# A spherical-harmonic tokenizer with one transformer layer: whole-step tables in a ring of three, other store queues, another interleaving

## The chip, the cores and the metric

The kernel runs on the 8 cores of one Trainium2 chip. Each core computes 4 of the 32 sequences and exchanges nothing with the others. The metric is the device time of the slowest core, in microseconds; the kernel before takes 582.67 us (median of 3 runs, 581.22 to 584.25).

## The reference, cut to what matters

```python
coeff = complex(x[..., 0], x[..., 1]) * sqrt_eig          # (32, 256 l, 257 m)
z = einsum('nlm,mlk->nkm', coeff, pct)                    # Legendre sums, 257 tables of 256 x 256
h = irfft(z, n=512, norm='forward')                       # (32, 256 tokens, 512)
h = h + gated_delta_net(layernorm(h))                     # q, k, v projections, 4-tap causal conv, silu,
                                                          # beta, decay; S = S*exp(g); dv = (v - k S)*beta;
                                                          # S += k dv; o = q S; rms norm, silu gate, o_proj
h = h + bitlinear_down(silu(bitlinear_gate(layernorm(h))) * bitlinear_up(layernorm(h)))   # ternary weights, FFN 1408
```

All is float32. The tables (`pct`, 67 MB) are the same for all cores, and each core reads all of them.

## The kernel before, in words

The 256 tokens of a sequence are computed in three blocks: block 0 is latitudes 0 to 63 of all 4 sequences, block 1 latitudes 64 to 127 of all 4, block 2 latitudes 128 to 255. Four units of 256 tokens come from them: unit 0 is block 0, unit 1 is block 1 (both "short"), units 2 and 3 are two sequences each of block 2.

**The Legendre sums** run in 64 steps (stage `L` in the written order; 16, 16 and 32 for the blocks). A step multiplies the scaled coefficients of its orders with 1 MB of table: 32 matmuls of 32 by 128 (L267) into one of two PSUM banks. The table of a step comes as two halves of 512 KB (`Legendre.load`, L244), issued by SyncE into a ring of five buffers; a half's buffer is free when its 16 matmuls are done (semaphore `l_summed`). After two steps (a "pair") ScalarE copies the bank to a stage buffer (L289), of which there are two, and 8 small DMAs (L313, `z_short`) or 4 (L307, `z_long`) store it to DRAM. SyncE issues these stores between its table loads, except for the last two pairs of a block, which ScalarE issues (`copier_stores`).

**A unit begins** when ScalarE at stage `z` has waited for all stores of the block and loaded the unit's orders back (`load_z`): 4 DMAs of 128 KB in runs of 256 bytes for a short unit (L927), one of 512 KB in runs of 4 KB for a long one (L930). TensorE turns them into tokens with the DFT matrix (`dft0`, `dft1`, L668), and then the attention of the unit follows: projections (L637), taps of the convolution, gram matrices (L746), the inverse of a unit triangular matrix (`t0`, `ct`, `tct`) and the output. The inverse starts with its strictly lower part cut by level on GpSimd (L1499), from whose level 0 VectorE takes identity minus the level (L1372); TensorE transposes that (L764, `t0`), ScalarE copies it (L1051), and the levels follow (L789 to L801).

**The weights** are 53 pieces of 256 KB, loaded by GpSimd into a ring of four: 20 pieces of attention weights (stage `a`) split in two float16 parts, and 33 of the FFN (stage `m`), of which 22 are made ternary and 11 are down weights. Two of the 11 have a place of their own (`EARLY_DOWN`, `wd_hi` and `wd_lo`); the other nine lie where the Legendre buffers were, and wait until those are done with (`legendre_over`). The FFN of a unit is 11 `F` stages (L849) and 11 `d` stages (L863).

**The order** is written out by hand in `ORDER`. Each engine walks through the same list and does its own part of each stage, so every engine is in order, and SyncE alone has its own loop.

## Time and profile before

| | |
|---|---|
| median of 3 runs | 582.67 us (581.22 to 584.25) |
| the profiled execution, its own time | 578.98 us |
| its span on core 3, the slowest | 577.2 us (the cores: 565.0 to 577.2) |
| TensorE matmuls busy | 473.2 us, 82% |
| VectorE, ScalarE, GpSimd busy | 338.5, 290.1, 229.9 us |
| DMA | 92.63 MB, mean 160 GB/s |
| table loads | 128 of 512 KB, median 6.7 us from issue to landing |

The page of the profile cuts the span into 40 slices of 14.4 us. Its digits are tenths of a slice in which an engine was busy, or the granted TensorE clock in tenths of full speed:

```profile
PE   0345654686837899999987899999999999999997
...
PEclk9875556697966999979999899999999999999999
DMA  8989996869785979988885202200001000000010
GB/s 236 320 261 324 300 327 208 276 176 348 241 307 143 292 257 335 302 300 292 313 286 188 75 19 56 73 1 3 1 0 37 2 2 1 0 20 19 2 38 36
```

The line of the DMA tells where the tables are loaded, that of PE where TensorE has work without a break. A share of busy time is a mean over stages with different limits, so the stretches are read one by one.

### The profile page before, as it was taken

The page shows a single profiled execution, that of the slowest core. Times are in us where ns is not written, and L with a number is a line of the kernel's source. Part 1 is how long each engine was busy: PE and PEld are TensorE (multiplying, and loading weights), DVE is VectorE, ACT ScalarE, POOL GpSimd, SP SyncE. Part 2 cuts the span into 40 slices and gives each one's busy share as a digit, 9 for nine tenths or more (in the row PEclk, how much of TensorE's full clock was granted, in tenths as well). Part 3 has the DMA queues.
Part 4 walks back from the last instruction along what each step waited for, and adds up shares of the span by engine and source line. Part 5 has one row for each costly group of instructions (what it writes and reads, how often), then busy time and mean ns, then how long its engine had stood idle before and what let it go on. Part 6 is the DMA issues. An engine that isn't in the chain of part 4 may idle for free.

```text
span 577.2 us, 12819 instructions; the slowest of 8 cores (565.0 to 577.2 us)
## 1 busy us (share of the span) xinstructions
PE 473.2 (82%) x4876; PEld 348.6 (60%) x4876; DVE 338.5 (59%) x862; ACT 290.1 (50%) x819; POOL 229.9 (40%) x309
## 2 busy tenths in 40 slices
PE   0345654686837899999987899999999999999997
PEld 0223333464726687568865678778876866666673
DVE  0300002485453988557886869888755577487674
ACT  0001002264517569637785577345665546675672
POOL 2000001211651435624776731821256335464654
PEclk9875556697966999979999899999999999999999
DMA  8989996869785979988885202200001000000010
GB/s 236 320 261 324 300 327 208 276 176 348 241 307 143 292 257 335 302 300 292 313 286 188 75 19 56 73 1 3 1 0 37 2 2 1 0 20 19 2 38 36
DMA packets 34893, 92.63 MB, mean 160 GB/s; under 512 B 9616, under 2 KB 13072, under 8 KB 34704
## 3 DMA queue, kind: packets, MB, share of 16 engines
q1 hardware_dynamic: 24880, 74.64, 39.0%
q0 software_dynamic: 4240, 13.90, 8.0%
q10 hardware_dynamic: 5712, 3.28, 2.4%
q8 instruction: 39, 0.64, 0.4%
q14 instruction: 22, 0.18, 0.1%
HBM read 86.81 MB, written 4.19 MB: 158 GB/s over the span
## 4 chain that ended last, share of the span: by engine, by line
PE 57%; DMA 20%; DVE 7%; ACT 5%; issue 3%; POOL 3%; ACTq 2%; SPq 2%; DVEq 0%
DMA table<-in_table 18%; PE bank L637 16%; PE bank L863 9%; PE bank L849 9%; PE bank L267 4%; PE bank L668 2%; PE bank L746 2%; PE bank L678 2%; DMA z_short<-z_stage 2%; PE bank L801 1%; ACT w_compare L958 1%; PE bank L755 1%; PE bank L799 1%; SPq L313 1%; PE bank L809 1%
## 5 line engine op out<-in xcount | busy, mean ns | idle before, releaser
L267 PE MATMUL bank<-table,x_scaled 128*32 128x128 f32 x2048 | 91.4, 317 | 70.0 <-DMA table<-in_table 68.8
L267 PEld LDWEIGHTS bank<-table,x_scaled 128*32 128x32 f32 x2048 | 59.9, 123 | 95.9 <-DMA table<-in_table 49.4
L1533 POOL DMA_DIRECT2D w_raw<-in_w_all x49 | 27.8, 567 | 193.2 <-DVE wa_lo L1175 109.3
L289 ACT ACTIVATE z_stage<-bank 128x512 f32<-128x512 f32 x32 | 19.1, 596 | 96.5 <-PE bank L267 89.5
L637 PE MATMUL bank<-xt_hi,wa_hi 128*128 128x256 f16 x192 | 53.9, 281 | 0.8 <-DVE xt_lo L1244 0.7
L637 PE MATMUL bank<-xt_lo,wa_hi 128*128 128x256 f16 x192 | 53.8, 280 | 0.0
L637 PE MATMUL bank<-xt_hi,wa_lo 128*128 128x256 f16 x192 | 53.7, 280 | 0.0
L1522 POOL TENSOR_TENSOR w_compare<-w_compare 128x256 f32<-128x256 f32 x33 | 28.1, 850 | 53.8 <-DVE w_compare L1420 53.6
L1550 POOL TENSOR_TENSOR w_compare<-w_compare 128x512 f16<-128x512 f16 x33 | 38.3, 1160 | 19.5 <-DVE w_compare L1189 18.9
L1420 DVE SCALAR_TENSOR_TENSOR w_compare<-bank,w_scale,w_compare 128x256 f32<-128x256 f32 x66 | 28.9, 479 | 24.1 <-ACT w_compare L1103 24.1
L849 PE MATMUL bank<-xt_hi,w_ternary 128*128 128x256 f16 x176 | 39.5, 273 | 1.6 <-DVE wd_lo L1198 1.2
L849 PE MATMUL bank<-xt_lo,w_ternary 128*128 128x256 f16 x176 | 39.5, 273 | 0.0
L958 ACT ACTIVATE w_compare<-w_raw 128x128 f16<-128x128 f32 x132 | 39.0, 304 | 0.8 <-PE bank L724 0.7
L849 PE MATMUL bank<-yt_hi,w_ternary 128*128 128x256 f16 x176 | 39.4, 273 | 0.0
L849 PE MATMUL bank<-yt_lo,w_ternary 128*128 128x256 f16 x176 | 39.4, 272 | 0.0
L1103 ACT ACTIVATE w_compare<-bank,w_scale 128x256 f32<-128x256 f32 x66 | 27.7, 473 | 20.1 <-PE bank L849 19.8
L1420 DVE SCALAR_TENSOR_TENSOR w_raw<-bank,w_scale,w_raw 128x256 f32<-128x256 f32 x66 | 28.8, 479 | 8.4 <-ACT w_raw L1103 8.3
L1103 ACT ACTIVATE w_raw<-bank,w_scale 128x256 f32<-128x256 f32 x66 | 27.8, 476 | 11.9 <-POOL hid_lo L1527 11.7
L1175 DVE SCALAR_TENSOR_TENSOR wa_lo<-w_raw,wa_hi 128x512 f16<-128x512 f32 x16 | 11.0, 702 | 36.7 <-ACT wa_hi L951 36.4
L1522 POOL TENSOR_TENSOR w_raw<-w_raw 128x256 f32<-128x256 f32 x33 | 24.2, 734 | 18.3 <-DVE w_raw L1420 18.3
L863 PE MATMUL bank<-wl_hi,hid_hi 128*128 128x512 f16 x72 | 27.3, 379 | 0.0
L863 PE MATMUL bank<-wl_lo,hid_hi 128*128 128x512 f16 x72 | 27.3, 379 | 0.0
(236 smaller groups left out, 1249.1 us busy)
## 6 DMA issues: line engine op xcount, KB each, us to landing
table<-in_table SPq DMA_DIRECT2D x128, 512.0 KB, 6.7
w_raw<-in_w_all POOLq DMA_DIRECT2D x53, 256.0 KB, 6.3
x_in<-in_x SPq DMA_DIRECT2D x1, 2056.0 KB, 12.1
z_short<-z_stage SPq DMA_DIRECT2D x96, 8.0 KB
z_tok<-z_long ACTq DMA_DIRECT2D x2, 512.0 KB, 3.8
out<-h SPq DMA_DIRECT2D x8, 128.0 KB, 2.4
out<-h SPq DMA_DIRECT2D x4, 256.0 KB, 2.1
z_long<-z_stage SPq DMA_DIRECT2D x56, 16.0 KB
```

What stands on the lines that cost most here:

```text
L267: mm = self.nc.tensor.matmul(out, flat[:, j, m * R:m * R + GROUP], table[:, g, j, :], start=(j == 0), stop=(j == J - 1 and m > 0), tile_po ...
L289: self.nc.scalar.activation(self.staged(pair), source, ACT.Copy).then_inc(self.copied, 1)
L637: mm = nc.tensor.matmul(out_ap, lhs[a](c), rhs[b](c), start=n == 0, stop=n == 3 * chunks - 1)
L668: mm = nc.tensor.matmul(bank(job, u)[:, sl(e * T, T)], chunk(c, e), dft_sb[:, 2 * e + c, :], start=(c == 0), stop=(c == 1))
L849: mm = nc.tensor.matmul(bank(job, r)[:, sl(at * T, T)], wt[:, n, sl(c * P, P)], y[:, c, :], start=not last, stop=last)
L863: mm = nc.tensor.matmul(bank(job, r)[:, :], a[:, (r * FC + f) % FFN_RING, sl(j * P, P)], b, start=(f == 0 and n == 0), stop=(f == FC - 1 a ...
L958: ins = nc.scalar.activation(above[at][:, sl(c * P, P)], raw_of("m", i)[:, sl(c * P, P)], ACT.Abs, accum_out=w_sum[:, at, c:c + 1])
L1103: ins = nc.scalar.activation(acc(kind, f, r, c), bank(job, r)[:, sl(c * T, T)], ACT.Copy, scale=group_scale(f, kind, c))
L1420: ins = nc.vector.scalar_tensor_tensor(part, bank(job, r)[:, sl(c * T, T)], group_scale(f, kind, 2 + c), part, ALU.mult, ALU.add)
L1522: nc.gpsimd.tensor_tensor(first, first, second, ALU.add).then_inc(sems[f"{kind}_sum"], 1)
L1533: pool.dma_start(raw_of(kind, i), w_all[A_PIECES + i if kind == "m" else i]).then_inc(raw_loaded[n % RAW_RING], 16)
L1550: nc.gpsimd.tensor_tensor(tern, tern, below[i % BELOW_RING][:, :], ALU.subtract).then_inc(tern_set, 1)
```

## The change

- A step's table is one load of 1 MB into a ring of three buffers (3 MB, before 2.5 MB), and TensorE waits once a step. The room comes from `EARLY_DOWN`: all 11 down weights now lie where the Legendre buffers were.
- Block 0 (the first of the three) has its stores issued by ScalarE, each pair's ahead of the next pair's copy. Of the last pair of each block ScalarE issues half the stores and SyncE the other half; all others are SyncE's.
- At the end of block 0 SyncE issues no table load until unit 0's orders are loaded back ("tables held").
- The columns of a bank and of the stage are laid out so that a short unit's orders come back with one DMA in runs of 4 KB; the DFT of a short unit then reads its weights (the stationary operand) with a step of two elements.
- Identity minus level 0 is computed by GpSimd, between its level 0 and level 1, and not by VectorE.
- The written order is another one throughout.

```diff
-EARLY_DOWN = 2
...
-T_RING, S_RING = 5, 2
-HALVES = L_STEPS * SLOTS
+T_RING, S_RING = 3, 2
...
-L L L L L L L L setup a L L L L L L L L L a z.0 L m a dft0.0 a dft1.0 a L L nx.0 a L a xt.0 a k0.0 a a a ba.0 L bb.0 k1.0 q0.0 L
...
+L L L L L L setup L L L m m L L L a L m a a L L L a L a a a z.0 a a a m L dft0.0 m dft1.0 L nx.0 a L xt.0 m L ba.0 k0.0 k1.0 L L
...
-        self.table = [sb(f"table{i}", [P, 1024]) for i in range(T_RING)]
+        self.table = [sb(f"table{i}", [P, 2048]) for i in range(T_RING)]
...
-    def load(self, eng, half):
-        if half >= T_RING:
-            eng.wait_ge(self.summed, half - T_RING + 1)
-        eng.dma_start(self.table[half % T_RING][:, :], self.source[half]).then_inc(self.t_loaded[half % T_RING], 16)
+    def load(self, eng, s):
+        if s >= T_RING:
+            eng.wait_ge(self.summed, s - T_RING + 1)
+        eng.dma_start(self.table[s % T_RING][:, :], self.source[s]).then_inc(self.t_loaded[s % T_RING], 16)
...
+        pe.wait_ge(self.t_loaded[s % T_RING], 16 * (s // T_RING + 1))
         for slot in range(SLOTS):
...
-                    col = ((s % 2) * SLOTS + slot) * P
+                    col = (slot * 2 + s % 2 if block < 2 else s % 2 * SLOTS + slot) * P
...
-            mm.then_inc(self.summed, 1)
+        mm.then_inc(self.summed, 1)
...
-        return flat.rearrange("p (e a k) -> p a e k", e=2, k=SHORT)
+        return flat.rearrange("p (a k s) -> p s a k", k=SHORT, s=SLOTS)
...
-    def copier_stores(self, pair):
-        return any(n - 2 <= pair < n for n in PAIRS_TO)
+    def store_by_copier(self, act, pair):
+        if pair + 1 in PAIRS_TO:
+            self.store(act, pair, range(GROUPS // 2))
+        elif self.block(2 * pair) == 0:
+            self.store(act, pair)
+
+    def store_by_loader(self, sp, pair):
+        if pair + 1 in PAIRS_TO:
+            self.store(sp, pair, range(GROUPS // 2, GROUPS))
+        elif self.block(2 * pair):
+            self.store(sp, pair)
...
+        for s in range(L_STEPS + T_RING + 2):
+            pair, odd_step = divmod(s - T_RING - 1, 2)
+            if pair >= 0 and not odd_step and pair + 1 in PAIRS_TO:
+                lg.store_by_loader(sp, pair)
+                if pair + 1 in PAIRS_TO[:1]:
+                    sp.wait_ge(z_loaded[PAIRS_TO.index(pair + 1)], 16)
+            if s < L_STEPS:
+                lg.load(sp, s)
...
+            if pair >= 0 and odd_step and pair + 1 not in PAIRS_TO:
+                lg.store_by_loader(sp, pair)
...
-            pe.wait_ge(z_loaded[u], 64 if is_short(u) else 16)
+            pe.wait_ge(z_loaded[u], 16)
...
-                orders = z_in(u).rearrange("p (t c e x) -> p t c e x", t=TT, c=2, e=2)[:, i]
-                chunk = lambda c, e: orders[:, c, e, :]
+                orders = z_in(u).rearrange("p (t c x e) -> p t c x e", t=TT, c=2, e=2)[:, i]
+                chunk = lambda c, e: orders[:, c, :, e]
...
         def legendre(s):
+            pair = s // 2
             if s % 2:
-                lg.copy(act, s // 2)
-                if lg.copier_stores(s // 2):
-                    lg.store(act, s // 2)
+                if pair and pair not in PAIRS_TO:
+                    lg.store_by_copier(act, pair - 1)
+                lg.copy(act, pair)
+                if pair + 1 in PAIRS_TO:
+                    lg.store_by_copier(act, pair)
...
-                for e in range(2):
-                    for n in range(2):
-                        act.dma_start(dst[:, e, n], src[:, e, n]).then_inc(z_loaded[u], 16)
+                act.dma_start(z_in(u), z[0][u].rearrange("x r k -> x (r k)")).then_inc(z_loaded[u], 16)
...
-            if n == GU_PIECES + EARLY_DOWN:
+            if n == GU_PIECES:
                 legendre_over(act)
...
+                if lv == 0:
+                    if u:
+                        job_filled(pool, "w1", u - 1)
+                    after(pool, "ct", u, 1)
+                    nc.gpsimd.tensor_tensor(inv[:, 1, :, :], ident.unsqueeze(1).to_broadcast([P, TT, P]), ct(0, u),
+                                            ALU.subtract).then_inc(sems["s0"], 1)
```

SyncE's queue up to the end of block 0 reads as follows before (the last two stores of block 0 that it issues; `table` is the ring, `l_summed` counts finished halves, `l_copied` copied pairs).

```order
L244 DMA table<-in_table 128x1024 [waits l_summed] x4
L313 DMA z_short<-z_stage 8x2x128 [waits l_copied]
L313 DMA z_short<-z_stage 8x2x128 x7
L244 DMA table<-in_table 128x1024 [waits l_summed] x4
L313 DMA z_short<-z_stage 8x2x128 [waits l_copied]
L313 DMA z_short<-z_stage 8x2x128 x7
L244 DMA table<-in_table 128x1024 [waits l_summed] x12
```

And now; `l_summed` counts steps, and `z_loaded0` is unit 0's orders.

```order
L242 DMA table<-in_table 128x2048 [waits l_summed] x15
L310 DMA z_short<-z_stage 8x2x128 [waits l_copied]
L310 DMA z_short<-z_stage 8x2x128 x3
L242 DMA table<-in_table 128x2048 [waits l_summed,z_loaded0]
L242 DMA table<-in_table 128x2048 [waits l_summed] x3
```

The stores of block 0's pairs are gone from SyncE's queue but for 4 of the last pair, and the load behind those (step 18) waits for unit 0's orders.

ScalarE's queue at the end of block 1 before: the last copy and stores of the block, unit 1's orders (L927), and only then the copy of unit 0's transposed difference (`inv`).

```order
L289 ACTIVATE z_stage<-bank 128x4x2x64 [waits l_stored1,l_summed]
L313 DMA z_short<-z_stage 8x2x128 [waits l_copied]
L313 DMA z_short<-z_stage 8x2x128 x7
L927 DMA w_tok<-z_short 128x4x64 [waits l_stored1,l_stored0]
L927 DMA w_tok<-z_short 128x4x64 x3
L1051 ACTIVATE inv<-bank 128x256 [waits bank_filled0]
L1012 ACT_TABLE_LOAD
L1012 ACTIVATE ch_v<-ch_v 128x4x256 [waits halo]
L1063 ACTIVATE c_t<-bank 128x64x2 [waits bank_filled1]
```

And now:

```order
L286 ACTIVATE z_stage<-bank 128x2x256 [waits l_stored1,l_summed]
L310 DMA z_short<-z_stage 8x2x128 [waits l_copied]
L310 DMA z_short<-z_stage 8x2x128 x3
L1054 ACTIVATE inv<-bank 128x256 [waits bank_filled1]
L1066 ACTIVATE c_t<-bank 128x64x2 [waits bank_filled2]
L930 DMA w_tok<-z_short 128x1024 [waits l_stored1,l_stored0]
```

The copy of `inv` and the first copy of a level (`c_t`) stand ahead of the load of unit 1's orders, which is one DMA.

GpSimd's queue at unit 0's levels before (`work` and `w_tok` hold the levels):

```order
L1533 DMA w_raw<-in_w_all 128x512 [waits raw_read] x2
L1499 TENSOR_TENSOR work<-nt,masks 128x256 [waits bank_emptied1]
L1499 TENSOR_TENSOR work<-nt,masks 128x256 x3
L1499 TENSOR_TENSOR w_tok<-nt,masks 128x256 x2
L1509 TENSOR_TENSOR corr<-halo,conv_w 128x144 [waits halo,bank_emptied7]
```

And now:

```order
L1535 DMA w_raw<-in_w_all 128x512 [waits w_compared]
L1552 TENSOR_TENSOR w_compare<-w_compare 128x512
L1495 TENSOR_TENSOR work<-nt,masks 128x256 [waits bank_emptied2]
L1501 TENSOR_TENSOR inv<-cst,work 128x256 [waits ct]
L1495 TENSOR_TENSOR work<-nt,masks 128x256 x3
L1495 TENSOR_TENSOR w_tok<-nt,masks 128x256 x2
```

The difference stands between level 0 and the other five.

## Rows read from the trace of the kernel before

**Rows 1.** the slowest core, its span and mean granted clock.

```profile
core 3: 577.2 us, clock 0.905
```

**Rows 2.** busy time by stretch of core 3; columns after the stretch: its length, busy us (instructions) by engine, granted clock, DMA share, GB/s.

```profile
0.00:20.00 20.00, 1.17 (x20) 1.11 (x20) 5.92 (x22) 1.28 (x1) 4.00 (x11) 1.00 0.90 263
20.00:84.00 64.00, 33.55 (x554) 20.20 (x549) 1.18 (x5) 6.14 (x13) 0.55 (x1) 0.60 0.95 304
84.00:106.00 22.00, 8.26 (x120) 6.46 (x112) 9.12 (x24) 5.91 (x18) 5.09 (x7) 0.73 0.70 215
106.00:169.00 63.00, 43.28 (x600) 33.62 (x600) 34.42 (x90) 28.27 (x74) 20.78 (x29) 0.83 0.85 285
169.00:190.00 21.00, 16.05 (x150) 13.76 (x154) 8.29 (x18) 11.54 (x40) 6.64 (x12) 0.67 0.56 164
190.00:312.00 122.00, 113.74 (x1583) 88.08 (x1574) 95.34 (x237) 83.47 (x274) 66.05 (x85) 0.97 0.88 294
312.00:330.00 18.00, 13.42 (x91) 10.38 (x92) 14.26 (x33) 11.65 (x45) 14.02 (x17) 0.91 0.28 78
330.00:577.00 247.00, 243.70 (x1783) 174.98 (x1781) 169.98 (x440) 141.82 (x358) 112.80 (x149) 1.00 0.07 18
```

**Rows 3.** waits in 84 to 313 us: us in total, times, longest.

```profile
PE bank L267 <- DMA table<-in_table: 20.7, 15, 5.1
```

**Rows 4.** order of time, SyncE, block 0: start, us, what.

```profile
57.92 4.25 SPq L313 DMA_DIRECT2D z_short<-z_stage  x8
```

**Rows 5.** order of time, end of block 0.

```profile
78.94 0.60 ACT L289 ACTIVATE z_stage<-bank 128x512 f32<-128x512 f32 x1 [7.20 <-PE bank L267]
79.57 3.94 ACTq L313 DMA_DIRECT2D z_short<-z_stage  x8
...
88.41 2.62 ACTq L927 DMA_DIRECT2D z_tok<-z_short  x4
...
94.78 5.08 PE L668 MATMUL bank<-dft_sb,z_tok 128*128 128x256 f32 x16 [9.62 <-DMA z_tok<-z_short]
...
106.85 1.08 PE L267 MATMUL bank<-table,x_scaled 128*32 128x128 f32 x16 [4.67 <-DMA table<-in_table]
```

**Rows 6.** from issue to landing of unit orders, short units, then long ones.

```profile
DMA to landing us min/median/max: 4.2/4.5/5.6
...
DMA to landing us min/median/max: 3.7/3.8/3.9
```

**Rows 7.** order of time, end of block 1.

```profile
165.90 2.54 POOL L1499 TENSOR_TENSOR work<-nt,masks 128x256 f32<-128x256 f32 x4
166.62 3.36 DVE L1372 TENSOR_TENSOR inv<-cst,work 128x256 f32<-128x256 f32 x1 [1.26 <-POOL work L1499]
...
170.03 0.69 PE L764 MATMUL bank<-cst,inv 128*128 128x128 f32 x2 [5.99 <-DVE inv L1372]
...
172.71 2.57 ACTq L927 DMA_DIRECT2D w_tok<-z_short  x4
175.33 0.39 ACT L1051 ACTIVATE inv<-bank 128x256 f32<-128x256 f32 x1 [10.62 <-issue]
...
175.76 1.11 PE L789 MATMUL bank<-inv,work 128*128 128x64 f32 x4 [2.35 <-ACT inv L1051]
```

**Rows 8.** order of time, after the last table step.

```profile
312.06 0.65 PE L267 MATMUL bank<-table,x_scaled 128*32 128x128 f32 x16 [0.48 <-DMA table<-in_table]
...
314.35 0.58 ACT L289 ACTIVATE z_stage<-bank 128x512 f32<-128x512 f32 x1
...
318.96 0.36 ACTq L930 DMA_DIRECT2D z_tok<-z_long  x1
```

**Rows 9.** the chain in order of time: start, us, what; a gate, a quarter of a gram, an `F`.

```profile
360.76 2.59 PE bank L637 x12
...
364.63 0.89 PE bank L746 x8
...
411.28 1.75 PE bank L849 x16
```

More of the change, by code:

```diff
@@ L295, in stores_of_ring, with store @@
         return 16 * sum(self.stores_of(p) for p in range(i, pairs, S_RING))
-    def store(self, eng, pair):
+    def store(self, eng, pair, groups=range(GROUPS)):
         eng.wait_ge(self.copied, pair + 1)
@@ L302, in store @@
         n = pair - (0, *PAIRS_TO)[block]
-        for g in range(GROUPS):
+        for g in groups:
             if block == 2:
@@ L365, in build @@
         late = lambda n, s, d=F32: sb(n, s, d, side="right")
-        t.update({n: late(n, [P, FC - EARLY_DOWN, PIECE], F16) for n in ("wl_hi", "wl_lo")})
+        t.update({n: late(n, [P, FC, PIECE], F16) for n in ("wl_hi", "wl_lo")})
         k_of[1] = late("ch_k1", [P, DC, SEQS, P])
@@ L456, in down_weights @@
     def down_weights(f):
-        late = f >= EARLY_DOWN
-        return tuple(t[n][:, f - EARLY_DOWN * late, :] for n in (("wl_hi", "wl_lo") if late else ("wd_hi", "wd_lo")))
+        return t["wl_hi"][:, f, :], t["wl_lo"][:, f, :]
     def by_group(ap):
@@ L601, in sync_program @@
         lg.load_last(sp)
-        pair = 0
-        for half in range(HALVES):
-            lg.load(sp, half)
-            if half == T_RING - 1:
+        for s in range(L_STEPS + T_RING + 2):
[6 more added lines that the diff above has]
+                lg.load(sp, s)
+            if s == T_RING - 1:
                 for dst, src in const_srcs:
                     sp.dma_start(dst[:], src).then_inc(const_loaded, 16)
-            if half >= T_RING and (half - T_RING) % (2 * SLOTS) == 2 * SLOTS - 1:
-                if not lg.copier_stores(pair):
-                    lg.store(sp, pair)
-                pair += 1
-        for pair in range(pair, L_PAIRS):
-            if not lg.copier_stores(pair):
-                lg.store(sp, pair)
+            if pair >= 0 and odd_step and pair + 1 not in PAIRS_TO:
+                lg.store_by_loader(sp, pair)
         for stage, r in SCHEDULE:
```

58 lines of the change are left out of this document (24 added, 34 removed).

## The prediction

> **What bounds the kernel now.** I read first the cores, then the stretches, then the waits, then the places in order of time. The slowest core ends at 577.2 us [rows 1], and I follow that one. Its stretches [rows 2] fall in two parts. From 330 us on TensorE is busy 243.7 of 247 us at the full clock and the DMA is nearly idle: that part can only be shortened by taking work out of TensorE, and the change takes none out. Up to 312 us, where the last table step ends, it is the other way round: the DMA's share is 0.95 in 20 to 84, 0.85 in 106 to 169 and 0.88 in 190 to 312, and TensorE is busy a half to nine tenths. So the end is the time of the last table step plus a fixed rest, and the question is how much earlier that step comes.
>
> The DMA's share gives what it left unused before 312 us: 2.0 us in the first 20, 3.2 in 20 to 84, 6.6 in 84 to 106, 9.5 in 106 to 169, 9.2 in 169 to 190 and 14.6 in 190 to 312 (each length times one minus its share), 45 us in all. That is the most that better feeding can win. TensorE gives the other bound. Its waits for tables behind 84 us are only 20.7 us, 15 waits [rows 3]; before that block 0 is the bare stream, in which nothing but table bytes counts. Behind 84 us its idle time is 228 minus 181 = 47 us (busy times of [rows 2]), so more than half is no wait for a table: the two dips at 84 to 106 and 169 to 190.
>
> **The first dip, the end of block 0** [rows 5]. The last copy starts at 78.94, ScalarE issues 8 stores in 3.94 us, waits until 88.41 for them to land, issues four loads in 2.62 us, and the DFT starts at 94.78: 15.8 us in which TensorE has two table steps and then nothing. After it TensorE has the ring's tables and runs dry again, 4.67 us until 106.85. Now: copy 0.6, four stores on each of two queues 2.0 (half of 3.94), landing 4.9 (83.51 to 88.41, kept), one issue 0.4, landing 3.8 (the long units' load has 4 KB runs too, 3.7 to 3.9, against 4.2 to 5.6 for the short ones [rows 6]). That is 11.7, so 4 us less. From both sides: if the held queue lets the stores land at once, up to 8 less; if SyncE's four stores stand behind 2 MB of tables that it issued ahead (2.1 MB at 304 GB/s is 6.9 us instead of 4.9), 2 less. The hold also leaves the DMA without tables from the landing of step 17 to that of step 18's issue; the dip has 6.6 unused microseconds already, since all five buffers were full while TensorE waited, so I count it as the same. I take 4.
>
> **The second dip, the end of block 1** [rows 7]. Two things meet. VectorE's first difference takes 3.36 us beside GpSimd's four level products, and TensorE waits 5.99 us for it. Then ScalarE, which is to copy its transposition, stands at the orders of unit 1 until 172.71 and issues for 2.57 us, so the copy comes at 175.33 though the transposition was ready before 170.8; TensorE waits 2.35 us. In the new order the copy and the first level's copy stand ahead of that load, and GpSimd makes the difference right behind level 0. A product of GpSimd is 0.64 us (2.54 by 4), so the difference is ready about 1.3 us after 165.90 instead of at 169.98: 2.8 us. The copy saves up to 4.5 us more (175.33 minus 170.8). Both are in one chain, 7.3 us; against them stands that the orders of unit 1 are now loaded after two more small stages, about 2 us of a unit that is needed later. I take 5, between 0 (the table stream sets the pace here) and 9.
>
> On this the GPSIMD Engine Reference of the Trainium skill (1. Specifications) says that GpSimd's interfaces to the SBUF are shared with VectorE, with contention for VectorE instructions that have two SBUF inputs. The 3.36 us beside four GpSimd products agree [rows 7]. By that rule GpSimd's extra product could hold up VectorE in its turn, by one product of 0.64 us a unit; the sum by it would be 2.6 us worse over four units at most.
>
> **SyncE's issuing in block 0** [rows 4]. Eight stores take 4.25 us of its queue, and a pair of steps is 2.1 MB, 6.9 us at 304 GB/s [rows 2]. More than half of the queue's time is stores, but ahead of it 2.5 MB are in flight. The share of 0.95 leaves 3.2 us in 64; the stores' move to ScalarE, idle here, wins between 0 and 3.2, I take 1.5. The DMA: Bandwidth & Descriptors page of the Trainium skill (Issuing engines are not separate DMA queues) says that starting DMAs on several engines only saves issue time, as all run on the same 16 engines. By that rule this term has no bandwidth in it, and is 0 where the share is at 1; here the row shows 0.95.
>
> **The weights move forward.** Ahead of stage z.0 there were 2 `a` stages and are now 6 and 4 `m`, so 8 more pieces of 256 KB, 2.1 MB, come in block 0's stream: 6.9 us later at its end, and as much less to load afterwards. While the DMA sets the pace the sum is zero; if TensorE's chains set it behind 106 us it costs up to 6.9. I take 0 and keep the end.
>
> **Ring of three.** 3 MB instead of 2.5 may be loaded ahead while TensorE does something else: 1.7 us more cover at 304 GB/s each time. Against it a dry TensorE waits for a whole MB, 1.7 us more. In 84 to 312 there are 15 such waits. From minus 5 to plus 12 (half of 15 by 1.7); I take 1 us of gain, since the long stages between steps are more in number than the waits.
>
> **After the last table step** [rows 8]. The last step ends at 312.7, its copy comes 1.6 us later behind a weight piece, and the load of unit 2's orders was issued at 318.96 behind FFN work. Now four stores are two on each queue and more attention work (gram of unit 1, two gates) covers the wait. TensorE is idle 4.6 us of 312 to 330; I take 1.5 as gained (0 to 4). What stands behind the last step on TensorE changes: a gram (four runs of 0.89, 3.6), a gate (2.6) and two pieces (0.5) came behind it; two `F` of 1.75 [rows 9], a level and one product (by the sizes of their matmuls about 1.8, an estimate) went ahead. That is 1.4 us more rest. Nine to eleven down pieces behind `legendre_over` are hidden by TensorE's full queue; so is VectorE's relief.
>
> **Strided weights of the DFT.** No row shows such a load. The 16 of a unit take 5.08 us at half clock [rows 5]; doubled it would be 5 us for unit 0 and 4 for unit 1, and nothing at the other end. Other operands of TensorE with steps show no extra time, so I take 0.
>
> **The sum**: 4 + 5 + 1.5 + 0 + 1 + 1.5 minus 1.4 is 11.6 us. The profiled execution took 578.98 us (1.8 outside its span), so 567.4. The median of the runs is 3.7 us above it: 571.1, say 571.
>
> **The rivals.**
> *The floor* (0.14): the order removes most dead time, and the last step comes when the DMA's bytes allow. 25 of the 45 unused us go: 582.7 minus 25 is 558. For it speaks that both dips are dead for TensorE and DMA at once; against it that TensorE is busy 113.7 of 122 us in 190 to 312, so that stretch alone cannot give more than 8.
> *Given back* (0.17): the time won at the dips is waited for at the next tables, since the pace between them is the stream's, and the heavier block 0 shifts everything: 580. For it: 0.95 and 0.88 of DMA share outside the dips [rows 2]; against it: the share in the dips is 0.70 and 0.56, and time there is lost for good.
> *The coarse ring starves TensorE* (0.19, slower than before): the place is each return to a dry ring behind block 0, the hold's first step among them. It decides if steps arrive just in time, that is if most of the 15 waits come dry. Price: 12.7 us for the ring (half of 15 by 1.7), 3 for the hold, less 9 for the dips' gain that stays: 6.7, which makes 589. For it: the 4.67 us wait behind the first dip with steps of half the size [rows 5]; against it: the first load behind the hold finds an empty queue and lands while the DFT runs (5.08 us).
> If the held queue or the single load did nothing (the stores landing no earlier), 4 us of the sum fall away: 575, inside the forecast.
>
> **How the numbers follow.** Forecast 0.50 (567 to 576). What a measurement can tell from no change is 0.5%, 2.9 us. Faster: 0.50, 0.14 and 0.04 of the third case, 0.68; same 0.13; slower 0.19. The range reaches from 560, half into the floor, to 586, half into the starving ring, with the ends of the ring and the weights in it.
>
> **What would show it.** Right: the last table matmul ends near 301 us on the slowest core; the time from block 0's last copy to the DFT is under 13 us; the wait for the first difference is gone; DMA share in block 0 at 0.97 or more; the rest behind the last step is within 2 us of 265. Wrong: table waits behind 84 us above 20.7 us, or an empty DMA after the hold for more than 7 us; a DFT of short units longer than 5.1 us would show the strided weights; a rest longer by more than 3 us would mean that the down pieces are not hidden.

## The result, and the profile after

The changed kernel takes 556.25 us median, against 583.46 for the kernel before on the same chip: a ratio of 0.953, 95% interval 0.949 to 0.957, or some 27 us less. The forecast was 571, range 560 to 586. The direction was right, the size was not: more than twice the gain of 11.6 us, and below the lower end of the range. (Ratios here compare undisturbed executions alone; where a run left too few of them for an interval, I give the times.)

The profiled execution took 556.34 us. Its slowest core is core 6, with busy tenths in 40 slices as before:

```profile
core 6: 554.5 us, clock 0.923
```

```profile
PE   0344545397668899999999999999999999999997
...
PEclk9996565788796979999999999999999999999999
DMA  8999995989977969989893220100100000001011
```

TensorE's row of nines begins with slice 15, as before, and now has no gap until the last slice; before it had sevens and eights in slices 21 to 23. The stretches of core 6, cut at the same events as in [rows 2] (end of block 0, end of block 1, last table step); columns as there:

```profile
0.00:20.00 20.00, 0.00 (x0) 0.00 (x0) 5.91 (x22) 1.28 (x1) 3.97 (x11) 1.00 0.89 266
20.00:85.00 65.00, 33.68 (x564) 26.20 (x564) 9.19 (x22) 11.47 (x46) 7.90 (x10) 0.73 0.97 314
85.00:105.00 20.00, 9.44 (x90) 7.35 (x93) 6.77 (x14) 8.54 (x28) 5.45 (x9) 0.67 0.75 243
105.00:165.00 60.00, 43.85 (x660) 38.08 (x652) 38.59 (x107) 32.57 (x94) 19.70 (x25) 0.83 0.91 279
165.00:182.00 17.00, 13.75 (x148) 11.84 (x149) 6.39 (x16) 5.54 (x24) 11.43 (x17) 0.70 0.83 279
182.00:295.00 113.00, 109.01 (x1544) 86.67 (x1547) 83.81 (x214) 82.51 (x232) 58.44 (x75) 0.97 0.89 304
295.00:310.00 15.00, 15.00 (x107) 11.11 (x99) 10.01 (x25) 8.63 (x36) 9.27 (x12) 1.00 0.32 94
310.00:554.00 244.00, 241.33 (x1781) 174.62 (x1779) 173.04 (x442) 144.35 (x365) 117.91 (x157) 1.00 0.07 20
```

The share column, second from the end, is the main reading: 0.95, 0.70, 0.85, 0.56 and 0.88 have become 0.97, 0.75, 0.91, 0.83 and 0.89. The DMA left 45 us unused before the last table step and now leaves 30. The last step's copy is the second clock:

```profile
294.45 1.08 PE L264 MATMUL bank<-table,x_scaled 128*32 128x128 f32 x32 [0.50 <-DMA table<-in_table]
295.59 0.60 ACT L286 ACTIVATE z_stage<-bank 128x512 f32<-128x512 f32 x1 [0.27 <-PE bank L264]
```

The last table matmul ends at 295.5, where it ended at 312.7: 17.2 us. The rest behind it is 259.0 us (554.5 minus 295.5) where it was 264.5: 5.5 us. Together 22.7, the difference of the two spans. The rest is the steadier clock of the two: over the eight cores it is 263.8 to 265.6 us before and 259.0 to 259.1 now. The 27 us of the comparison are larger because the profiled execution of before was a quick one (578.98 against a median of 583).

The end of block 0 in order of time, to be laid beside [rows 5]:

```profile
85.29 0.62 ACT L286 ACTIVATE z_stage<-bank 128x512 f32<-128x512 f32 x1 [11.09 <-DMA z_short<-z_stage]
85.94 1.43 SPq L310 DMA_DIRECT2D z_short<-z_stage  x4
85.94 1.33 ACTq L310 DMA_DIRECT2D z_short<-z_stage  x4
...
88.75 0.36 ACTq L930 DMA_DIRECT2D z_tok<-z_short  x1
...
92.95 8.71 SPq L242 DMA_DIRECT2D table<-in_table  x4
93.06 3.75 PE L672 MATMUL bank<-dft_sb,z_tok 128*128 128x256 f32 x8 [4.04 <-DMA z_tok<-z_short]
```

From the copy to the DFT it is 7.8 us (forecast 11.7, before 15.8), but the copy itself comes 6.4 us later: it waited 11.09 us for the stage buffer, and 2 MB of weights are in block 0 now. The DFT itself starts 1.7 us earlier than before. The end of block 1, beside [rows 7]:

```profile
162.90 0.67 POOL L1495 TENSOR_TENSOR work<-nt,masks 128x256 f32<-128x256 f32 x1 [10.34 <-DVE nt L1367]
163.65 1.05 POOL L1501 TENSOR_TENSOR inv<-cst,work 128x256 f32<-128x256 f32 x1
...
165.91 0.66 PE L768 MATMUL bank<-cst,inv 128*128 128x128 f32 x2 [3.51 <-DVE pt L1367]
166.61 0.38 ACT L1054 ACTIVATE inv<-bank 128x256 f32<-128x256 f32 x1 [3.26 <-PE bank L768]
168.38 1.08 PE L793 MATMUL bank<-inv,work 128*128 128x64 f32 x4 [1.81 <-issue]
```

GpSimd makes the difference in 1.05 us behind one level, the copy follows at once, and TensorE's 5.99 and 2.35 us of waits here are 3.51 (for something else, VectorE's `pt`) and 1.81.

### The profile page after: what moved, and what is told of

Read it like the earlier page. It is cut to its first block, busy times and chain, and to the rows that moved or that the text cites. A ratio compares the mean times of both kernels' runs of the same rounds, so it can differ in the third digit from the quotient of the medians.

```text
span 554.5 us, 12752 instructions; the slowest of 8 cores (545.1 to 554.5 us)
## 1 busy us (share of the span) xinstructions
PE 466.1 (84%) x4876; PEld 355.9 (64%) x4876; DVE 333.7 (60%) x858; ACT 294.9 (53%) x822; POOL 234.1 (42%) x313
## 2 busy tenths in 40 slices
DMA packets 21741, 92.63 MB, mean 167 GB/s; under 512 B 4400, under 2 KB 7856, under 8 KB 13360
## 4 chain that ended last, share of the span: by engine, by line
PE 66%; DMA 21%; DVE 6%; ACT 2%; issue 2%; POOL 1%; ACTq 1%; SPq 0%; DVEq 0%
PE bank L641 17%; DMA table<-in_table 15%; PE bank L853 13%; PE bank L867 10%; PE bank L264 6%; DMA w_raw<-in_w_all 4%; PE bank L750 3%; DMA z_short<-z_stage 2%; PE bank L682 2%; PE bank L793 2%; PE bank L759 1%; PE bank L805 1%; PE bank L813 1%; PE bank L823 1%; PE bank L672 1%
## 5 line engine op out<-in xcount | busy, mean ns | idle before, releaser
L264 PE MATMUL bank<-table,x_scaled 128*32 128x128 f32 x2048 | 86.2, 322 | 66.3 <-DMA table<-in_table 66.2
L264 PEld LDWEIGHTS bank<-table,x_scaled 128*32 128x32 f32 x2048 | 67.1, 128 | 79.8 <-issue 78.1
L1552 POOL TENSOR_TENSOR w_compare<-w_compare 128x512 f16<-128x512 f16 x33 | 38.3, 1162 | 20.6 <-DVE w_compare L1192 20.1
L867 PE MATMUL bank<-wl_hi,hid_hi 128*128 128x512 f16 x88 | 33.4, 379 | 0.0
L867 PE MATMUL bank<-wl_lo,hid_hi 128*128 128x512 f16 x88 | 33.4, 379 | 0.0
L867 PE MATMUL bank<-wl_hi,hid_lo 128*128 128x512 f16 x88 | 33.4, 379 | 0.0
## 6 DMA issues: line engine op xcount, KB each, us to landing
x_in<-in_x SPq DMA_DIRECT2D x1, 2056.0 KB, 12.1
```

What stands on the lines that cost most here:

```text
L264: mm = self.nc.tensor.matmul(out, flat[:, j, m * R:m * R + GROUP], table[:, slot, g, j, :], start=(j == 0), stop=(j == J - 1 and m > 0), t ...
L867: mm = nc.tensor.matmul(bank(job, r)[:, :], a[:, (r * FC + f) % FFN_RING, sl(j * P, P)], b, start=(f == 0 and n == 0), stop=(f == FC - 1 a ...
L1552: nc.gpsimd.tensor_tensor(tern, tern, below[i % BELOW_RING][:, :], ALU.subtract).then_inc(tern_set, 1)
```

## The experiments

### Order, early difference, or transport

**order_only**: the kernel before with the new order and nothing else.

```diff
-L L L L L L L L setup a L L L L L L L L L a z.0 L m a dft0.0 a dft1.0 a ...
+L L L L L L setup L L L m m L L L a L m m a a L L L a L a a a z.0 a a a ...
```

> The kernel before with nothing but the new written order. Theory 1, the order: what I mis-sized is the interleaving, which takes dead time out of the stretch from 105 to 190 us; this kernel then keeps at least two thirds of the gain of 27 us, a time of 558 to 566 us, and the last table step ends before 300 us. Theory 2, the transport: the ring of whole steps, the held tables, the stores' queues and the one load bring most of it; this kernel then stays at 572 us or above.

588.1 us, ratio 1.009 (1.006 to 1.012): slower. The end of block 0 takes longer than in [rows 5], 20.1 us from the copy to the DFT:

```profile
82.20 0.60 ACT L289 ACTIVATE z_stage<-bank 128x512 f32<-128x512 f32 x1 [8.79 <-PE bank L267]
...
92.63 4.67 ACTq L927 DMA_DIRECT2D z_tok<-z_short  x4
...
102.31 3.75 PE L668 MATMUL bank<-dft_sb,z_tok 128*128 128x256 f32 x8 [12.58 <-DMA z_tok<-z_short]
```

That is not what makes it slow: order_pool5 below has the same 19.9 us there (82.55 to 102.43) and is 3.1% faster. TensorE waits for VectorE's difference three times here, where the kernel before has only the wait of [rows 7] (us in total, times, longest):

```profile
PE bank L764 <- DVE inv L1372: 15.4, 3, 6.3
```

Two of them, 9.1 us, are behind the last table step, and the rest is 271.8 us where it was 264.5.

**old_order**: the reverse, the changed kernel with the old order (two `m` stages behind the last `L`, as the room in the memory asks).

> The changed kernel with the old written order (its two last weight pieces ahead of the last table step are moved right behind it, since their place is now the Legendre buffers'). Theory 1, the order: at least two thirds of the gain is gone, 574 us or above. Theory 2, the transport: 557 to 566 us. If both this one and the new order alone are above 570 us, the parts need one another, as the order is written for a ring of whole steps.

567.4 us, 0.972 (0.969 to 0.976): 11 us above the changed kernel, between the two theories. Its waits show two that the new order does not have, or only as 0.8 us (the first):

```profile
PE bank L756 <- POOL inv L1489: 7.1, 1, 7.1
PE bank L855 <- DVE ch_q L1404: 6.7, 1, 6.7
```

In order of time the second stands behind the last table step (the last row of tables and the first `d` stage):

```profile
293.47 1.08 PE L252 MATMUL bank<-table,x_scaled 128*32 128x128 f32 x32 [0.59 <-DMA table<-in_table]
...
303.98 0.58 PE L855 MATMUL bank<-wl_hi,hid_hi 128*128 128x512 f16 x1 [6.66 <-DVE ch_q L1404]
```

The last step ends at 294.6 of a span of 563.9, as early as in the changed kernel. What the old order loses here, it loses in the rest: 269 us and not 259. Not all of it is the order's: ring6_only below, the kernel before with the same two `m` stages moved behind the last `L`, has a rest of 268.7 to 271.3 us on its eight cores, where the kernel before has 263.8 to 265.6. So about half of the 10 us comes with these two stages.

**dve_t0**: the changed kernel with the first difference on VectorE at stage `t0`, as before.

```diff
+            nc.vector.tensor_tensor(inv[:, 1, :, :], ident..., ct(0, u), ALU.subtract)   # stage t0, VectorE
...
-                    nc.gpsimd.tensor_tensor(inv[:, 1, :, :], ident..., ct(0, u), ALU.subtract)   # behind level 0
```

> The changed kernel with identity minus level 0 on VectorE again. By the sum of the prediction 2 to 3 us longer (558 to 559), with waits of TensorE's transposition for VectorE of 3 to 6 us in a unit, as before. If the new order covers it, the same within 1 us.

574.5 us, 0.990 (0.985 to 0.995), where 558 to 559 was expected: that one instruction, four times in the program, is worth some 20 us here. The other pair of runs that differ in it alone says the same: order_only and order_pool5, 1.009 and 0.978, 18 us. The waits of its slowest core, then unit 1 in order of time (a few rows of each engine):

```profile
PE bank L768 <- DVE inv L1375: 15.8, 3, 7.0
```

```profile
232.67 3.00 POOL L1502 TENSOR_TENSOR work<-nt,masks 128x256 f32<-128x256 f32 x4 [0.65 <-DVE nt L1367]
...
235.80 1.05 DVE L1189 TENSOR_TENSOR w_compare<-w_raw,w_half 128x512 f16<-128x512 f32 x1
236.76 1.15 DVE L1192 SCALAR_TENSOR_TENSOR w_compare<-w_raw,w_half 128x512 f16<-128x512 f32 x1
...
238.71 1.99 DVE L1192 SCALAR_TENSOR_TENSOR w_compare<-w_raw,w_half 128x512 f16<-128x512 f32 x1
...
240.62 0.41 DVE L1375 TENSOR_TENSOR inv<-cst,work 128x256 f32<-128x256 f32 x1
...
241.09 0.69 PE L768 MATMUL bank<-cst,inv 128*128 128x128 f32 x2 [7.03 <-DVE inv L1375]
```

The instruction takes 0.41 us and waits for nothing: its input was there from about 233.5. It stands behind two weight pieces in VectorE's queue. The contention that I had read from unit 0 (3.36 us) is not what costs; the place in the queue is. Most of the cost is behind the last table step: two of the three waits, 8.7 us, are there, and the rest is 272.0 us where the changed kernel has 259.0 (eight cores: 271.7 to 272.6, and 259.0 to 259.1), while the last table matmul ends 3.4 us later (298.9). The Trainium skill, PSUM — Partial Sum Buffer (Engine vs sequencer instructions), calls the queues of ScalarE, VectorE and GpSimd strict FIFO; the rows agree, 7 us for an instruction of 0.41.

**dve_early** asks whether the engine matters: VectorE again, but written where the levels are cut.

```diff
+            if (stage, i) in after_levels:      # the later of lb and gk of the unit
+                t0(i)                           # on VectorE
```

> The changed kernel, with the first difference on VectorE again, but written right behind the later of the stages lb and gk of its unit, where the levels are cut, instead of at t0. Theory P (the place in an in-order queue is what GpSimd's move bought, not the engine): the waits of TensorE for the first difference stay under 3 us in sum and the ratio to the kernel before is that of the changed kernel, 0.953 to 0.960. Theory E (the engine matters: VectorE is too full or contends with GpSimd's products): the waits of 4 to 7 us for each of units 1 to 3 come back and the ratio is 0.98 to 0.99.

556.2 us, 0.959 (0.951 to 0.967), and TensorE's matmuls show no wait for the difference any more: the early place brings back nearly all of the 20 us on either engine. That the engine makes no difference at all is not shown. The interval leaves up to 1.4%, and on this kernel's slowest core the rest is 264.0 us, 5.0 longer than the changed kernel's, while its last table matmul ends 5.9 us earlier (289.6), for a reason that I have not found. On VectorE beside GpSimd's products the instruction takes 0.80 to 0.87 us, and 0.41 in the row above, beside none. The GPSIMD Engine Reference of the Trainium skill (1. Specifications) says that GpSimd shares its SBUF interfaces with VectorE, with contention for VectorE instructions that have two SBUF inputs. The two durations agree, and the 0.4 us between them are small beside what the place costs.

**pool_t0_only** and **order_pool**: the GpSimd difference put into the kernel before, alone and with the new order. **order_pool5** is order_pool again, for a narrower interval.

```diff
+                if lv == 0:
+                    nc.gpsimd.tensor_tensor(inv[:, 1, :, :], ident..., ct(0, u), ALU.subtract)
```

> The kernel before, with nothing changed but the first difference, which GpSimd makes between its level 0 and level 1. Prediction's account (only unit 0's wait of 5.99 us goes, 2.8 us of it): 0.995. Theory I (the old order was written round a late difference, the new one round an early one): little in the old order, 0.99 to 1.00, while the new order without it loses 20 us. Theory J (GpSimd's difference is worth the same in any order): 0.965 to 0.975.

582.2 and 583.5 us, where the kernel before had 577.1, 579.0 and 583.0: no gain that can be seen.

> The kernel before with the new order and the first difference on GpSimd; ring of five halves, stores, unit orders in four loads and weights' places as before. Theory I (order and early difference belong together and make the change): 0.96 to 0.97, where the order alone gave 1.009. Theory T (the transport makes it: ring of 3 MB, held tables, one load): 0.985 to 1.00, and the ring of 3 MB is what the rest of the gain hangs on.

0.979, but 0.964 to 0.995.

> The same kernel as order_pool, in more rounds, since its interval of 0.964 to 0.995 does not tell whether the order and the early difference together are half of the change (0.975 to 0.98) or a fifth of it (0.99).

569.5 us, 0.978 (0.974 to 0.982). So the order alone loses 0.9%, the difference alone gives nothing, and both together give 2.2%, 13 us: less than theory I had said and more than theory T. Neither is a term by itself.

### The end of block 0

**no_hold**: the changed kernel without the wait that holds the tables.

```diff
-                if pair + 1 in PAIRS_TO[:1]:
-                    sp.wait_ge(z_loaded[PAIRS_TO.index(pair + 1)], 16)
```

> The changed kernel without the wait of the table loads for unit 0's orders. If the hold is what brings the DFT of unit 0 early, its start goes from 93 us to 96 us or later and the time is 3 us longer (559 us); if the hold only leaves the DMA empty for the same time as is won, the time stays within 1 us of 556.

560.2 us, 0.961 (0.958 to 0.964): the hold is worth 0.8%, 4.7 us, and the last table matmul ends 4.2 us later (299.7).

```profile
85.74 0.63 ACT L286 ACTIVATE z_stage<-bank 128x512 f32<-128x512 f32 x1 [10.30 <-DMA z_short<-z_stage]
...
89.39 0.36 ACTq L928 DMA_DIRECT2D z_tok<-z_short  x1
...
101.65 3.75 PE L670 MATMUL bank<-dft_sb,z_tok 128*128 128x256 f32 x8 [12.40 <-DMA z_tok<-z_short]
```

Issued nearly as early as in the changed kernel (89.39 and 88.75), the load now takes 12.3 us to the DFT and not 4.3: SyncE has issued three table loads ahead of it, at 87.79, which the hold keeps back.

**four_loads**: the short units' orders in four loads of 256-byte runs, with the old layout and the DFT's weights without a step.

```diff
-                act.dma_start(z_in(u), z[0][u].rearrange("x r k -> x (r k)")).then_inc(z_loaded[u], 16)
+                for e in range(2):
+                    for n in range(2):
+                        act.dma_start(dst[:, e, n], src[:, e, n]).then_inc(z_loaded[u], 16)
```

> The changed kernel with the short units' orders laid out as before the change: four loads of 128 KB in runs of 256 bytes, and the DFT's weights read without a step. If the reload's 2.6 us of issue and its small runs are what costs, both short units start later and the time is 3 to 6 us longer (559 to 562). If the strided weights cost as much as the load saves, it is the same within 1 us.

559.1 and 560.6 us, where the kernel before had 579.8 median: about 0.965, without an interval. What the single load is worth in the time stays open. TensorE waits 8.1 to 11.5 us for unit 0's orders on the eight cores (8.8 on core 7, the slowest), where the changed kernel has 4.0 to 6.3; so the load does come sooner. But the 10.8 us wait for unit 1's orders is core 7's alone, and core 7 alone is late: 558.8 us, the other seven 544.0 to 550.5, where the changed kernel has 545.1 to 554.5. Eight matmuls of the DFT take 3.75 us with and without the stepped weights: that term was zero, as forecast.

**sp_stores**: block 0's stores by SyncE again.

```diff
-        elif self.block(2 * pair) == 0:
-            self.store(act, pair)
...
-        elif self.block(2 * pair):
+        else:
             self.store(sp, pair)
```

> The changed kernel with block 0's stores issued by SyncE (the last pair still split). If SyncE's store time holds up table loads of 1 MB, block 0's DMA share falls from 0.97 to about 0.94 and the time is 2 to 4 us longer (558 to 560). By the rule that all queues share the same engines, no more than 1 us.

549.4 us, 0.947 (0.945 to 0.950), where 558 to 560 was expected, or the changed kernel's time within 1 us. Against 0.953 (0.949 to 0.957) for the changed kernel this is about 3 us less, with intervals that overlap by a hair: the move to ScalarE gains nothing and seems to cost. In the changed kernel the last two copies of block 0 start at 73.56 and 85.29, here at 70.67 and 79.47, since ScalarE has no stores ahead of them. That the DFT starts no earlier (93.76) shows that this is not the whole of it; where the 3 us come from is open. The last table matmul ends at 287.4 here.

### The ring

**halves6** and **halves5**: the changed kernel with tables in halves of 512 KB, in a ring of six (3 MB, as now) and of five (2.5 MB, as before).

```diff
+H_RING = 6
...
-            eng.wait_ge(self.summed, s - T_RING + 1)
-        eng.dma_start(self.table[s % T_RING][:, :], self.source[s]).then_inc(self.t_loaded[s % T_RING], 16)
+        for half in (2 * s, 2 * s + 1):
+            if half >= H_RING:
+                eng.wait_ge(self.summed, half - H_RING + 1)
+            eng.dma_start(self.table[half % H_RING][:, :], self.source[half]).then_inc(self.t_loaded[half % H_RING], 16)
```

> The changed kernel with loads of 512 KB in runs of 4 KB into a ring of six, the same 3 MB. If larger loads with runs of 8 KB feed the DMA better, block 0's rate falls from 314 to about 304 GB/s and the time is 4 to 8 us longer (560 to 564 us). If only the bytes ahead count, it is the same within 1.5 us, or 1 to 2 us shorter since a buffer comes free after half a step.

> The changed kernel with halves of 512 KB in a ring of five, 2.5 MB as before the change; against the ring of six (548.7 us) it tells what the sixth half is worth. If bytes ahead are what feeds the stretch from 105 us on (DMA share 0.78 before, 0.97 with six halves), it is 5 us or more slower than with six, 554 to 562 us. If depth is not what matters, it is within 2 us of 549, and the gain comes from the queues and the reload.

548.7 us, 0.941 (0.937 to 0.945), and 561.1 us, 0.967 (0.962 to 0.971). Half a MB more of ring is 2.6%, 15 us; cutting the loads in two at the same 3 MB is 1.2%, 7 us, where a gain of at most 2 us had been expected. The stretches of 106 to 190 and 190 to 280 of the slowest core (columns as in [rows 2]), first with six halves, then with five, then of the changed kernel:

```profile
106.00:190.00 84.00, 69.11 (x978) 56.76 (x971) 49.25 (x135) 47.01 (x138) 33.16 (x45) 0.84 0.97 307
190.00:280.00 90.00, 87.00 (x1239) 69.29 (x1240) 69.40 (x174) 67.07 (x194) 48.51 (x60) 1.00 0.96 307
```

```profile
106.00:190.00 84.00, 66.62 (x890) 53.69 (x883) 45.60 (x126) 43.66 (x133) 30.31 (x41) 0.80 0.89 282
190.00:280.00 90.00, 81.61 (x1154) 64.05 (x1152) 65.14 (x164) 60.34 (x173) 44.18 (x54) 0.98 0.85 280
```

```profile
106.00:190.00 84.00, 64.60 (x894) 54.89 (x887) 50.55 (x139) 43.97 (x133) 33.69 (x45) 0.83 0.90 280
190.00:280.00 90.00, 86.70 (x1217) 69.29 (x1215) 67.46 (x170) 63.58 (x182) 45.46 (x56) 0.96 0.89 303
```

With six halves the stream hardly stops (0.97, 0.96). With three whole steps a load can only be issued once a whole step is summed. The Trainium skill, DMA: Bandwidth & Descriptors (Bandwidth, Measured), advises batches of at least 1 MiB for three quarters of the peak, from loads that GpSimd issued. Here 512 KB loads moved 307 GB/s where 1 MB loads moved 280, and in 20 to 84 us, where the share is 0.97 or more with either, they moved 318 and 317. So the size of a load gave nothing at either place. That the ring's grain is what is left is argued: the two kernels differ in both at once.

**best**: halves6 with block 0's stores by SyncE.

> The changed kernel with tables in halves of 512 KB in a ring of six (3 MB, as in three buffers of 1 MB), and block 0's stores by SyncE. Theory A (the two gains are in different stretches, block 0 and behind it): both add up, 0.9406 + 0.9473 - 0.9529 = 0.935. Theory B (both only take up the same unused DMA time before the last table step): the ratio stays at 0.940 or above.

543.1 to 545.8 us, 0.940 (0.933 to 0.947). Whether the two gains add cannot be told from the ratio, whose interval holds both 0.935 and 0.941. Its times lie 3 us under those of halves6, but it ran on another chip, and there the kernel before was 3 us faster too; so it is no faster than halves6 as far as is shown.

**ring6_only** and **ring6_order_pool** put the six halves into the kernel before, alone and with the new order and the GpSimd difference.

```diff
-EARLY_DOWN = 2
...
-T_RING, S_RING = 5, 2
+T_RING, S_RING = 6, 2
```

> The kernel before with a ring of six halves (3 MB) and not five, the room taken from the two early down weights as in the changed kernel; the written order is the old one but for two m stages, which stand behind the last table step. Theory D (the deeper ring is worth the same in any order): as between rings of five and six halves in the changed kernel, 0.9406 to 0.9666, so minus 0.026 and 0.974. Theory O (the old order's long gaps between steps are what stops the ring, at the end of both blocks, and half a MB more does not bridge them): 0.985 to 1.00.

> The kernel before with three parts of the change and no more: the new order, the first difference on GpSimd, and 3 MB of ring (six halves of 512 KB). Stores, unit orders in four loads and nothing held, as before. Theory D (depth and order are what the change consists of): 0.979 minus 0.026, 0.953, the changed kernel's own ratio. Theory T (the held queue and the single load matter as much: 0.960 to 0.966 for the changed kernel without either of them): 0.96 to 0.97.

0.993 (0.990 to 0.996) and 0.980 (0.977 to 0.982). The first is no plain measure of the ring: its last table matmul ends 6.0 us earlier than before (306.7), and its rest is 6.8 us longer (271.3), since the two `m` stages that lost their place now stand there. The second is order_pool5's 0.978 over again, outside both theories: without the transport the sixth half gives nothing in the time, with it 2.6%. On the mean of the eight cores the last table matmul does end 4.3 us earlier than in order_pool5 (297.5 and 301.8), but not on the slowest (306.6 and 305.6). Its end of block 0 takes 21.7 us from the copy at 79.67 to the DFT, where order_pool5 has 19.9:

```profile
89.85 5.62 ACTq L924 DMA_DIRECT2D z_tok<-z_short  x4
...
101.36 3.75 PE L665 MATMUL bank<-dft_sb,z_tok 128*128 128x256 f32 x8 [14.86 <-DMA z_tok<-z_short]
```

A deeper ring that runs ahead of an unheld queue puts more tables in front of the unit's orders. By these two times that can be about 2 us of what the sixth half fails to give, not all of it.

### The place of SyncE's stores

The trace of ring6_order_pool also had 31 us (22.1 at the short blocks' stores, 8.6 at the long one's) in which SyncE stood at a store that waited for ScalarE's copy, with table loads behind it. The change puts these stores one step later among the loads, which I had not priced. **late_stores** adds that to ring6_order_pool, **late_only** to the kernel before, **early_stores** takes it away from halves6.

```diff
-            if half >= T_RING and (half - T_RING) % (2 * SLOTS) == 2 * SLOTS - 1:
+            if half >= T_RING + SLOTS and (half - T_RING - SLOTS) % (2 * SLOTS) == 2 * SLOTS - 1:
```

> ring6_order_pool with one thing more: SyncE issues a pair's stores one step (two halves) later among its table loads, as the changed kernel does. Theory S (a store that waits for ScalarE's copy stands ahead of table loads whose buffers are free: 22.1 us of such waits in 20 to 310, the longest 13.9, against 4.3 us in halves6; that is why the ring of six gave nothing there): these waits fall under 8 us, the DMA share in 106 to 190 rises from 0.79 to above 0.90 and the ratio goes from 0.980 to 0.950 to 0.960. Theory T (the transport at the ends of the blocks makes the difference to 0.9406): the ratio stays within 0.972 to 0.98.

> The kernel before, with SyncE's stores one step later among its table loads and nothing else. Theory S: SyncE's waits for z_stage (28.6 us in 20 to 310 before) mostly go, but the old order and the ends of the blocks still limit the stream: 0.985 to 0.993. If the old order hides these waits altogether: 0.995 to 1.005.

> halves6 with one thing undone: SyncE's stores of all pairs but the blocks' last ones stand one step earlier among the table loads, as in the kernel before. Theory S: waits for ScalarE's copy in SyncE's queue above 12 us and a ratio of 0.960 to 0.972, where halves6 had 0.9406. Theory T: 0.94 to 0.945.

0.970 (0.961 to 0.979), 0.988 (0.982 to 0.994) and 0.940 (0.935 to 0.945). In the old order the later place gives 1.2%, 7 us, as theory S had it for this kernel: SyncE's waits for `z_stage`, 28.6 us before, are 1.5. In halves6 it gives nothing, though the waits come back:

```profile
SPq L313 <- ACT z_stage L289: 18.3, 6, 7.8
SPq L307 <- ACT z_stage L289: 11.9, 9, 3.7
```

30 us of waits in the queue that feeds the tables, and the time is 0.940 against halves6's 0.941, which has 12.1 us of them in the same 20 to 310 us (the 4.3 that I compared with were of 84 to 290). My theory that they explained why ring6_order_pool stayed at 0.98 falls: late_stores closes 1 of the 4% (its interval leaves 0 to 2), and its share in 106 to 190 rises to 0.85 and not above 0.90. That with everything else in place the waits fall where the ring is full anyway is a guess. What is left of the 4% is what else the two kernels differ in: the hold, the single load, the divided and ScalarE's stores.

## Why the prediction was wrong, point by point

Three runs divide the gain into steps. Beside the ratio stand two times of the slowest core of each profiled execution:

| kernel | ratio | last table matmul ends | rest behind it |
|---|---|---|---|
| before | 1 | 312.7 | 264.5 |
| order_pool5: new order, GpSimd difference | 0.978 | 305.6 | 260.7 |
| halves5: the transport too, 2.5 MB of ring | 0.967 | 299.1 | 259.0 |
| changed: ring of three whole steps | 0.953 | 295.5 | 259.0 |

By the ratios the steps are 13, 6 and 8 us, by the profiled executions 10.9, 8.2 and 3.6. The forecast had for the same three (second dip 5, after the last step 1.5, minus 1.4) 5.1; (first dip 4, SyncE 1.5) 5.5; and 1. The intervals leave 2 to 4 us on each step, and the steps depend on their sequence: by old_order the order is worth 11 us (with the two `m` stages) and the other parts 16. The middle one was near in its sum, and by luck: one of its terms was too small and the other had the wrong sign. In the profiled executions the last table matmul came 17.2 us earlier, where the sum has 11.5, and the rest became 5.5 us shorter, where it has 0.1. Of the prediction's own signs of being right, these two missed.

- **The GpSimd difference: 2.8 us forecast, 18 to 20 measured in the new order.** This is the step that failed first. I priced it at one place, where [rows 7] showed a wait, and put it at nothing behind the last table step, where I called VectorE's relief hidden by TensorE's full queue without a row for it. The old order has no wait there, and in it the move gives nothing (pool_t0_only); the new order has, and with the instruction back in its old place three units wait 15.8 us and the rest is 13.0 us longer. I judged a move between two queues by the waits of an order that was being replaced in the same change.
- **After the last step: 0.1 us forecast, 5.5 measured.** TensorE is idle 3.2 us there (259.0 minus 255.8 busy) and was 8.0 before. The largest single wait that went is this one of the kernel before, ahead of the first `d` stage; old_order has it with 6.7:

```profile
PE bank L863 <- DVE ch_q L1420: 4.1, 1, 4.1
```

  I had read 312 to 330 as a mean (4.6 us idle) and not asked which wait it was.
- **Second dip: 5 us forecast, not measured by itself.** At its place the wait for the difference went (5.99 us, now 3.51 for `pt`), and the copy no longer stands behind a load. The DFT of unit 1 starts 6.5 us earlier (179.30 after 185.75), but that is not the new order's doing: in order_pool5 it starts at 188.36, and in old_order, which has everything but the new order, at 174.57. Where in the stream order_pool5 wins its 7.1 us is not shown.
- **Ring of three: +1 us forecast, 8 measured by the ratio, 3.6 by the last table matmul.** I bounded its gain at 5 us and its loss at 12. TensorE's waits for tables behind 84 us are 26.1 us in 21 waits in halves5, and in 84 to 296 now:

```profile
PE bank L264 <- DMA table<-in_table: 15.0, 9, 3.5
```

  Those 11 us of waits are not 11 us of time: the last table matmul ends only 3.6 us earlier. The sign of the grain was right: whole MBs cost 7 us against halves of the same depth.
- **First dip: 4 us forecast, about 6 measured.** The 7.8 us from the copy to the DFT in the changed kernel flatter the change, as its copy is late. old_order has the transport with the weights where they were before: 9.9 us from its copy at 77.93 to the DFT at 87.85, 5.9 less than in [rows 5], and the DFT 6.9 us earlier. Against the new order without the transport (order_pool5, 102.43) the DFT of halves5 (92.08) is 10.3 us earlier. I kept the stores' landing at 4.9 us of [rows 5].
- **The weights: 0 us forecast, within 0 to 6.9.** With them in block 0 the DFT of unit 0 starts at 93.06 and not at 87.85, 5.2 us later. The lateness of the copy is theirs and ScalarE's stores' together: without the weights it is at 77.93, with them but without those stores at 79.47 (sp_stores).
- **SyncE's issuing: +1.5 us forecast, about minus 3 measured.** The share in block 0 did rise to 0.97, as I had said it would, but sp_stores keeps 0.96 and is faster. A better share in a stretch was no proof that the edit made it.
- **The hold's gap and the strided weights** cost nothing that can be seen: the tables resume at 92.95, 4.2 us behind the load's issue, and the DFT is as long. **The down pieces**, which I had called hidden, are so in the new order, whose rest is shorter; in the old one they are not, as ring6_only's rest of 271.3 us shows.
- **The rivals.** The floor (558) came nearest, with 0.14: the DMA left 30 us unused, not the 20 that it had assumed. Its ceiling for 190 to 312, "not more than 8", held for what it counts, TensorE's idle time, which went from 8.3 to 4.0 us; the stretch itself is 9 us shorter, since 4.7 us of TensorE's work now stand elsewhere. The starving ring had a mechanism that is there, with the wrong price: 7 us between halves6 and the changed kernel, and no loss against five halves.

Not tried: the single load and the hold together undone at 3 MB, a hold at the end of block 1, and the ring of six in the old order without moving the down weights.

## What to carry to other kernels

When a change writes the order anew, an operation's price can't be read from its waits in the old order: ask when its input is ready and what stands ahead of it in its engine's queue in the new one. An in-order engine makes a short instruction as late as everything written before it; here 0.4 us of work was worth some 20 us by its place, most of it behind the stretch in which the wait had been looked for. Depth of prefetch, order and how a reload gets through the queue can't be priced one by one either: half a MB more of ring gave 2.6% with the changed kernel's stores, load and hold, and nothing that the time shows with the new order alone. Two clocks tell more than one: the time of the last table step and the rest behind it showed which part each edit had moved.

## What was not expected of the hardware

One 512 KB load of 4 KB runs takes 4.3 us to its use when the tables are held and 12.3 us when three table loads were issued just ahead of it, though another engine issued them. Loads of 512 KB in 4 KB runs carry the stream at least as fast as loads of 1 MB in 8 KB runs (318 against 317 GB/s in 20 to 84 us, 307 against 280 in 106 to 190), with 30,957 packets in place of 21,741: the number of packets did not show in the time. GpSimd's identity minus level took 0.73 to 1.05 us, VectorE's 0.41 in dve_t0 and 0.80 to 0.87 beside GpSimd's products in dve_early, against the 3.36 of [rows 7], which no run explains.
